# Expert results added to the chosen rows by index, tokens stored during the attention, nine expert weight buffers

## The edit

Unnormalised rows of a batch go to the output from inside the attention, in parts of 512 KB, before GpSimd normalises them in `U`. The scaling back, the dense gates and the dense final pass are gone. The 2 x 8 picked rows of each of 128 (batch, expert) pairs are gathered back from the output by index; the token numbers of all pairs are spread over the partitions through TensorE, and for each slot k VectorE builds a 128 x 128 matrix of shares (which pair adds what to which slot), so that a token picked by several experts gets the sum in each of its slots. Sixteen small matmuls and adds follow, and sixteen stores by index; slots that repeat a token already served get an index out of bounds, which is dropped. The expert weights have nine buffers: in `V`, in `U` (whose contents are no longer needed) and in the logits of q = 0.

```diff
+        share = AF[1][:, 0:2048].rearrange("p (q n) -> p q n", q=2)
...
-        VG = V[:].rearrange("p (c k x) -> p c k x", c=4, k=2)
-        W1B = VG[:, :, 0, :].rearrange("p c (e h) -> p c e h", e=EG)
-        W2B = VG[:, :, 1, :].rearrange("p c (e k o) -> p c e k o", e=EG, k=4)
+        WB = [V[:, 0:4096], V[:, 4096:8192], V[:, 8192:12288], Uf[:, 0:4096], Uf[:, 4096:8192], V[:, 12288:16384],
+              Uf[:, 8192:12288], Uf[:, 12288:16384], Af[:, 0:4096]]
+        NWB, NWS = len(WB), 5
+        W1B = [w[:, 0:2048].rearrange("p (e h) -> p e h", e=EG) for w in WB]
+        W2B = [w[:, 2048:4096].rearrange("p (e k o) -> p e k o", e=EG, k=4) for w in WB]
...
+            def store_tokens(b, j):
+
+                if b >= 2 and j == 0:
+                    sp.wait_ge(sem(f"tokens_out{b % 2}"), 16 * 4)
+                sp.wait_ge(sem("os_ev"), 16 * b + 4 * j + 4)
+                i = NT * b + 8 * j
+                sp.dma_start(out_nat[:, i:i + 8, :], U[:, i:i + 8, :]).then_inc(sem(f"tokens_out{b % 2}"), 16)
...
             def load_experts(g):
                 e = slice(EG * g, EG * g + EG)
-                sp.dma_start(W1B[:, g % 4], io["L1_ffn_weight1"][e, 0:D, :].rearrange("e d h -> d e h")).then_inc(sem(f"ew_in{g % 4}"), 16)
-                sp.dma_start(W2B[:, g % 4].rearrange("p e k o -> p e (k o)"),
-                             io["L1_ffn_weight2"][e, 0:HID, :].rearrange("e (p k) o -> p e (k o)", k=4)).then_inc(sem(f"ew_in{g % 4}"), 16)
-
+                if g >= NWS:
+                    sp.wait_ge(sem(f"ew_in{g % NWS}"), 32 * (g // NWS))
+                sp.dma_start(W1B[g % NWB], io["L1_ffn_weight1"][e, 0:D, :].rearrange("e d h -> d e h")).then_inc(sem(f"ew_in{g % NWS}"), 16)
+                sp.dma_start(W2B[g % NWB].rearrange("p e k o -> p e (k o)"),
+                             io["L1_ffn_weight2"][e, 0:HID, :].rearrange("e (p k) o -> p e (k o)", k=4)).then_inc(sem(f"ew_in{g % NWS}"), 16)
+
+            for b in range(2):
+                turn_keys(b + 1)
+                for j in range(4):
+                    store_tokens(b, j)
+            turn_keys(3)
+            store_tokens(2, 0)
+            store_tokens(2, 1)
             store_rows(0)
+            store_tokens(2, 2)
             store_rows(1)
             sp.wait_ge(sem("st_mm"), UB * 3)
             load_experts(0)
+            store_tokens(2, 3)
+            store_tokens(3, 0)
             store_rows(2)
+            store_tokens(3, 1)
+            store_tokens(3, 2)
             sp.wait_ge(sem("pv_mm"), NU)
             load_experts(1)
+            store_tokens(3, 3)
             load_experts(2)
             store_rows(3)
-            sp.wait_ge(sem("gate_ready"), 1)
-            for g in range(3, NG):
-                if g >= 4:
-                    sp.wait_ge(sem("e2_mm"), g - 3)
+            sp.wait_ge(sem("rows_out0"), 16 * 8)
+            sp.wait_ge(sem("g_mm"), 16)
+            load_experts(3)
+            load_experts(4)
+            sp.wait_ge(sem("lg_mm"), 16)
+            load_experts(5)
+            sp.wait_ge(sem("rows_out1"), 16 * 8)
+            load_experts(6)
+            load_experts(7)
+            sp.wait_ge(sem("gexp_ready"), 1)
+            sp.wait_ge(sem("spot_ready"), 1)
+            load_experts(8)
+            for g in range(NWB, NG):
+                sp.wait_ge(sem("e2_mm"), g - NWB + 1)
                 load_experts(g)
-            for q, t, n in out_parts:
-                sp.wait_ge(sem("fin_ready"), 16 * q + (t + n) // 2)
-                for b in range(2 * q, 2 * q + 2):
-                    i = T * b + t
-                    sp.dma_start(out_nat[:, i:i + n, :], U[:, i:i + n, :]).then_inc(sem("out_done"), 16)
-            sp.wait_ge(sem("out_done"), 16 * 2 * len(out_parts))
+            for b in range(2):
+                sp.wait_ge(sem(f"tokens_out{b}"), 16 * 8)
...
+            turn_rows(0)
+            pe.wait_ge(sem("once_dve"), MADE["place"])
+            pe.wait_ge(sem("xt_ev"), 32)
+            for q in range(2):
+                for i in range(2):
+                    mm = pe.matmul(PS[:, 2 * q + i, :], ones, spread_place[:, q, 512 * i:512 * i + 512], start=True, stop=True)
+                mm.then_inc(sem("place_mm"), 1)
+            turn_rows(1)
+            pe.wait_ge(sem("place_ev"), 2)
...
-            pe.wait_ge(sem("oe_ready"), 1)
-            pe.wait_ge(sem("gate_ready"), 2)
-            for g in range(8 * B):
-                q, t = g // 16, 2 * (g % 16)
-                if g >= 4:
-                    pe.wait_ge(sem("fin_ready"), g - 3)
-                for j in range(2):
-                    mm = pe.matmul(PS[:, g % 4, 256 * j:256 * j + 256], LG[q][:, 128 * (t + j):128 * (t + j) + 128],
-                                   outE[:, q].rearrange("p b o -> p (b o)"), start=True, stop=True)
-                mm.then_inc(sem("fin_mm"), 1)
+            pe.wait_ge(sem("once_dve"), MADE["results"])
+            for n in range(2 * TOPK):
+                q, k = divmod(n, TOPK)
+                if n >= 8:
+                    pe.wait_ge(sem("fin_ready"), n - 7)
+                pe.matmul(PS[:, n % 8, 0:D], share[:, q, 128 * k:128 * k + 128], outE[:, q, :], start=True, stop=True
+                          ).then_inc(sem("fin_mm"), 1)
...
+                    pool.wait_ge(sem(f"tokens_out{b % 2}"), 16 * 4 * (b // 2 + 1))
...
+            def gather_tokens(q):
+                for k in range(TOPK):
+                    pool.indirect_dma_start(token[q][k], None, out_rows, bass.IndirectOffsetOnAxis(orow[:, q, k:k + 1], 0)
+                                            ).then_inc(sem("token_in"), 16)
...
+            pool.wait_ge(sem("gexp_ready"), 2)
+            pool.wait_ge(sem("once_dve"), MADE["place"])
+            for b in range(2):
+                pool.wait_ge(sem(f"tokens_out{b}"), 16 * 8)
+            for q in range(2):
+                pool.iota(slot[:, q, :], [[128, TOPK]], base=0, channel_multiplier=1).then_inc(sem("slot_ready"), 1)
+                gather_tokens(q)
+            for n in range(2 * TOPK):
+                q, k = divmod(n, TOPK)
+                pool.wait_ge(sem("fin_ready"), n + 1)
+                pool.indirect_dma_start(out_rows, bass.IndirectOffsetOnAxis(srow[:, q, k:k + 1], 0), token[q][k], None,
+                                        bounds_check=B * TOK - 1, oob_is_err=False).then_inc(sem("out_done"), 16)
...
+            act.wait_ge(sem("spot_ready"), 2)
+            for q in range(2):
+                act.wait_ge(sem("place_mm"), q + 1)
+                act.activation(places[:, q, :], PS[:, 2 * q:2 * q + 2, :].rearrange("p b n -> p (b n)"), ACT.Copy).then_inc(sem("place_ev"), 1)
...
-            def mark_gates(q):
-                dve.wait_ge(sem("gexp_ready"), q + 1)
-                later(dve.match_replace(LG[q], topv[:, q, :], LG[q], TAKEN))
-
-            def keep_gates(q):
-                dve.scalar_tensor_tensor(LG[q], LG[q], 0.5 * TAKEN, EXL[q], ALU.is_lt, ALU.mult).then_inc(sem("gate_ready"), 1)
+            def spread_places(q):
+                for k in range(TOPK):
+                    ins = dve.tensor_scalar(spread_place[:, q, 128 * k:128 * k + 128], ident, place[:, q, k:k + 1], 128.0, ALU.mult, ALU.mult)
+                return ins
+
+            def add_share(q, k):
+
+                x = share[:, q, :] if k == 0 else spread_place[:, q, :]
+                later(dve.tensor_scalar(x, places[:, q, :], place[:, q, k:k + 1], ptop[:, q, k:k + 1], ALU.is_equal, ALU.mult))
+                if k:
+                    later(dve.tensor_tensor(share[:, q, :], share[:, q, :], x, ALU.add))
...
-            mark_gates(1)
+            top_weights(1)
+            spread_places(0)
+            spread_places(1).then_inc(sem("once_dve"), 1)
             pooled(0)
-            keep_gates(1)
-            top_weights(1)
             weigh_rows(1)
             pooled(1)
 
+            def first_rows(q):
+
+                dve.wait_ge(sem("slot_ready"), q + 1)
+                later(dve.max_index(owner[:, q, :], place[:, q, :], places[:, q, :]))
+                later(dve.tensor_tensor(again[:, q, :], owner[:, q, :], slot[:, q, :], ALU.not_equal))
+                later(dve.scalar_tensor_tensor(srow[:, q, :], again[:, q, :], 4.0 * B * TOK, orow[:, q, :], ALU.mult, ALU.add))
...
-                if s == 0:
-                    mark_gates(0)
-                if s == 1:
-                    keep_gates(0)
+                if s < 2 * TOPK:
+                    add_share(s // TOPK, s % TOPK)
+                if s in (4, 12):
+                    first_rows(s // 8)
                 if s == 2:
                     for q in range(2):
                         later(dve.tensor_scalar(b2r[:, q, :], b2n, ersum[:, q:q + 1], None, ALU.mult))
-                if s < NG:
-                    for j in range(8 * s, 8 * s + 8):
-                        ins = dve.tensor_scalar(U[:, j, :], U[:, j, :], WS[:, 1, j:j + 1], WS[:, 0, j:j + 1], ALU.mult, ALU.add)
-                    if s == NG - 1:
```

(115 more changed lines are left out.)

## What the kernel has to compute

```python
logits = jnp.einsum('bsd,ed->bse', x, gate_w) + gate_b
probs = jax.nn.softmax(logits, axis=1)
vals, idx = jax.lax.top_k(probs.transpose(0, 2, 1), K)      # K = 8, E = 64
...
pooled = jnp.einsum('bked,bke->bed', gathered, topv)
h = jax.nn.gelu(jnp.einsum('ebd,edh->ebh', h, weight1), approximate=False)
...
out = jnp.einsum('ebh,eho->ebo', h, weight2)
...
outputs = outputs.at[jnp.arange(Bn)[:, None], flat_idx].add(weighted)
...
t = t + _L1_attn_ref(_ln_t(t), L1_attn_Wq, L1_attn_Wk, L1_attn_Wv)
t = t + _L1_ffn_ref(_ln_t(t), L1_ffn_gate_w, L1_ffn_gate_b, L1_ffn_weight1, L1_ffn_weight2)
```

## The kernel as it stood

| | before |
|---|---|
| time, median of 3 | 2003.51 us (2000.11 to 2005.36) |
| the profiled execution's own time | 1999.07 us |
| its span | 1997.2 us |
| mean granted TensorE clock | 0.935 of full speed |
| TensorE / VectorE / ScalarE / GpSimd busy | 1690.9 / 1559.1 / 1024.9 / 525.2 us |
| DMA, whole span | 110.41 MB, 55 GB/s |
| expert weight loads, 1024 KB each, issue to landing | 32, median 7.5 us |
| output stores of 512 KB, issue to landing | 12, median 4.9 us |

### One profiled run, no edit

The page is one execution under the profiler, slowest core; times in us unless marked ns, Lnnn a source line. Parts: engine busy times, 40 slices in busy tenths (PEclk is TensorE's granted clock), DMA queues, the critical chain, the costliest instruction groups (busy, mean ns, idle before and its releaser), DMA issues.

```text
span 1997.2 us, 30446 instructions
## 1 busy us (share of the span) xinstructions
PE 1690.9 (85%) x11232; PEld 1044.6 (52%) x11232; DVE 1559.1 (78%) x3120; ACT 1024.9 (51%) x1520; POOL 525.2 (26%) x601
## 2 busy tenths in 40 slices
PE   8773777899789987388999999998999999995567
PEld 8741222699689987144444444444444544452226
DVE  5786999538866589599988998789887888849635
ACT  5387000133536144377777666766667676675110
POOL 2243667100091042424740220002620030006000
PEclk9886999999799999599999999999999999998679
DMA  6560363000000041000100020001210110003696
GB/s 169 217 152 22 77 131 78 1 1 2 1 1 1 1 133 44 3 1 1 32 12 1 11 33 1 1 1 22 64 43 1 43 43 1 1 24 124 216 328 174
DMA packets 130897, 110.41 MB, mean 55 GB/s; under 512 B 39744, under 2 KB 108736, under 8 KB 130208
## 3 DMA queue, kind: packets, MB, share of 16 engines
q1 hardware_dynamic: 130240, 107.41, 19.0%
q0 software_dynamic: 512, 1.05, 0.2%
HBM read 81.32 MB, written 20.83 MB: 51 GB/s over the span
## 4 chain that ended last, share of the span: by engine, by line
PE 59%; DVE 19%; ACT 8%; issue 7%; DMA 4%; POOL 2%; SPq 1%; POOLq 0%; DVEq 0%; ACTq 0%
PE PS L510 5%; PE PS L512 5%; PE PS L511 5%; PE PS L529 5%; PE PS L530 5%; PE PS L531 5%; PE PS L1428 4%; PE PS L1437 4%; DVE U L1130 4%; PE PS L492 4%; ACT V L1644 3%; PE PS L1355 3%; DMA V<-in_L_ffn_weight 3%; PE PS L1580 3%; DVE MI L905 2%
## 5 line engine op out<-in xcount | busy, mean ns | idle before, releaser
L742 ACT ACTIVATE Z<-PS,MI 128x1024 f32<-128x1024 f32 (+2 forms) x288 | 300.1, 1042 | 257.5 <-PE PS L512 220.8
L925 DVE TENSOR_TENSOR DB<-Z 128x1024 f16<-128x1024 f32 (+2 forms) x288 | 332.8, 1156 | 95.5 <-ACT Z L745 52.7
L905 DVE TENSOR_REDUCE MI<-PS 128x1 f32<-128x512 f32 (+2 forms) x576 | 356.9, 640 | 38.2 <-PE PS L492 21.7
L745 ACT ACTIVATE Z<-PS,MI 128x1024 f16<-128x1024 f32 (+2 forms) x288 | 298.3, 1036 | 0.0
L1130 DVE TENSOR_TENSOR U<-A,PS 128x1408 f32<-128x1408 f32 x108 | 166.2, 1615 | 1.6 <-PE PS L1546 1.6
L687 POOL TENSOR_SCALAR Z<-U,Z 128x128 f32<-128x128 f32 x104 | 65.3, 640 | 364.5 <-PE PS L531 243.2
L670 POOL TENSOR_SCALAR U<-U,Z 128x128 f32<-128x128 f32 x128 | 72.0, 578 | 325.8 <-DVE MI L957 325.8
L1142 POOL TENSOR_TENSOR U<-A,U 128x1408 f32<-128x1408 f32 x36 | 113.8, 3190 | 88.4 <-DVE MI L1906 33.4
L1552 PE MATMUL PS<-U 128*32 128x352 f32 x1152 | 111.0, 482 | 0.1
L529 PE MATMUL PS<-Z,A 128*128 128x512 f16 (+3 forms) x288 | 104.5, 363 | 5.7 <-ACT CST L753 5.7
L529 PE MATMUL PS<-Z,V 128*128 128x512 f16 (+3 forms) x288 | 104.5, 363 | 4.0 <-ACT CST L753 4.0
(11 more groups left out here) (429 smaller groups left out, 3722.9 us busy)
## 6 DMA issues: line engine op xcount, KB each, us to landing
V<-in_L_ffn_weight SPq DMA_DIRECT2D x32, 1024.0 KB, 7.5
A<-x_planes SPq DMA_DIRECT2D x24, 528.0 KB, 9.3
U<-in_x SPq DMA_DIRECT2D x16, 512.0 KB, 4.0
V<-in_x SPq DMA_DIRECT2D x4, 2048.0 KB, 13.8
Z<-in_x SPq DMA_DIRECT2D x16, 512.0 KB, 4.5
token_rows<-U SPq DMA_DIRECT2D x16, 512.0 KB, 3.2
U<-e_planes SPq DMA_DIRECT2D x48, 132.0 KB, 7.2
out<-U SPq DMA_DIRECT2D x12, 512.0 KB, 4.9
```

Of the source, the lines that this page charges most:

```text
L742: act.activation(EX32[u % 2][:, 0:w], s, ACT.Exp, scale=SCALE / (QUP * KUP), bias=pb).then_inc(sem("ex_ev"), 1)
L745: act.activation(EHI[u % 3][:, 0:w], s, ACT.Exp, scale=SCALE / (QUP * KUP), bias=pb).then_inc(sem("hi_ev"), 1)
L905: dve.tensor_reduce(bm[:, g % 2, t, k:k + 1], PS[:, 4 + chunk_no[c] % 2, 0:w], AX.X, ALU.max).then_inc(sem("ch_ev"), 1)
L925: dve.tensor_tensor(ELO[u % 3][:, 0:w], EX32[u % 2][:, 0:w], EHI[u % 3][:, 0:w], ALU.subtract).then_inc(sem("lo_ev"), 1)
```

## A guess before measuring

The prediction took the last 140 us as a chain of row gather, expert loop bound through its weight loads, and final pass with store. Terms -37 - 9 + 3 = -43 us gave 1959 us, range 1940 to 1978.

## On the chip

The kernel now needs 2.8% less time.

The changed kernel takes 1945.55 us (median of 4, 1941.3 to 1946.83) against 2002.57 us of the kernel before, measured together. The ratio is 0.9717, 95% interval 0.9699 to 0.9735: 57 us or 2.8% faster. The forecast was 1959 us in a range of 1940 to 1978.

The account below looks back on a forecast made before the run.

Parts of the forecast that it names:

- three terms of the forecast's sum: Behind the attention: expert loop -37 us, end -9 us, contention with the row gather plus spreading matmuls +3 us; sum -43 us.
- The expert loop: Nine groups loaded ahead, tenth requested about 10 us in, seven groups in 45 us, 10 us to results: 37 us earlier.
- the tenth group's request: In the expert loop: the tenth group's load is requested when the first has been used, about 10 us in.
- VectorE's gate passes and token scaling: Work removed behind the attention: two mark and keep pairs of 4.4 us each and 34.1 us of token scaling.
- The end: After the results: sixteen indirect stores in 20 to 25 us, 28 us in all against 37, 9 us saved.
- The row gather ahead of the loop: Before the expert loop: early expert loads share the DMA engines with the critical row gather, 2 us back.
- the spreading matmuls: The small matmuls that spread the places were to cost another 1 us.
- The rival, a starved TensorE at two batch starts: In the attention: in-order store queue delays next batch's keys, 28 us at each of two starts, 2016 us; slower given 0.04.

## Looking back

### Why the prediction was right, and by which terms it was off

The forecast was 43 us faster; measured were 57 us, inside the range and in the direction forecast. (Taken from 2003.51 us, 43 us less are 1960.5 and not 1959.) All three terms of the forecast's sum were off to the same side: by 5.3 us in the expert loop, 1.7 at the end, and 7.7 ahead of the loop, where it had the direction wrong.

The main cause, nearly three fifths of the gain, is the nine weight buffers: with the buffers set back to four in the changed kernel the expert loop (from the first expert product to the first of the small final products) takes 93.5 us in place of 60.6, and the time is 1978.17 us in place of 1945.55.

**The expert loop, forecast 37 us shorter.** It got 42.3 us shorter, 102.9 to 60.6. The mechanism was right: groups loaded ahead leave fewer loads for the loop. The forecast's steps were the tenth group's request 10 us after the pooled rows, seven remaining groups in 45 us, and 10 us from the last landing to the results. Measured from the first expert product, the request came after 6.8 us (1859.15), the last landing 44.4 us later (1903.6), and the results 9.3 us after that (1912.9). So the mis-sized term is the first one, 10 us for 6.8; counting from 1858 where the old loop began at 1857.0 makes up another microsecond. That the 45 us came out is luck, as two errors in it cancel. The rate was 363 GB/s over the loop's loads (1852 to 1904 us) and not 330. And more than seven groups were left: 16.2 MB moved in these 44.4 us, against 14.7 MB for seven groups, because the last of the nine groups ahead were still on their way and token gathers ran too. The 330 GB/s came from a loop where each load had to wait for a used buffer. From 1867 to 1950 us the old loop moved 304 GB/s on average, with stretches of 2 us between 16 and 405; the engines stood all but still between loads. With a standing queue they moved 371 to 386 GB/s.

**VectorE's gate passes and token scaling, listed as removed work.** In a ring of four buffers such passes are dear. In the old kernel, one more pass of 4.4 us in front of the first groups made the loop 4.4 us longer. In the changed kernel with four buffers, two passes of 4.4 us (maxima whose result is not used, in the old passes' place) made it 5.1 us longer. With nine buffers the same two passes cost 1.6 us in the loop. Their removal is worth little by itself once the loads run ahead; most of the gain can be booked on the buffers alone, 36.4 us (98.6 to 62.2) with the passes in and 32.9 (93.5 to 60.6) with them out. The scaling's 34.1 us were replaced by about 2 us of shares a group; that swap alone was not tried.

**The end, forecast 9 us shorter.** It got 10.7 us shorter, 37.3 to 26.6. The forecast had 28 us: 1 ahead, 20 to 25 for sixteen stores by index, about 5 for the last to land. Measured were 2.1 from the first final product to the first store, 20.3 for the stores at 0.98 and 0.30 us each, and 4.2 behind them. The 1.28 us that it took as the upper price of a store was the mean of twelve gathers, one of which took 4.82 us, with a median of 0.94. With eight of the stores left out the stretch from the first store to the end of the span shrank by 10.9 us, so their issue on GpSimd is what sets the end.

**The row gather ahead of the loop, forecast 3 us longer for contention and the spreading matmuls.** This step failed: the stretch got 4.7 us shorter. From the last indices to the first expert product it is 21.0 us before and 17.1 after; the other 0.8 us came ahead of the indices. What the forecast missed stood in the same row as that 1.28 us. In the old kernel one VectorE pass over 128 x 4096 with two SBUF operands held GpSimd's last gather instruction for 3.9 us, 4.82 for 0.94, and the changed kernel has no such pass there. The Trainium skill, "SBUF — State Buffer", section "Who interferes with whom", says that a VectorE instruction with two SBUF inputs contends with a GpSimd instruction that reads SBUF; the trace agrees, with 4.82 us beside this pass and 0.94 to 0.95 beside a pass of the same length that reads one input of full length.

The contention with the weight loads was real, but it was no new cost. In the changed kernel a gather lands 6 us after its issue (median) and not 2.5, and with four buffers it is 2.6. For the one gather that something waits for, the last, the old kernel paid the same: it landed 4.6 us after its instruction's end, beside the fourth group's load, and 4.6 us after it in the changed kernel. With the pass moved behind the gather in the old kernel, which moved that load as well, it was 1.6 us, and the way from the indices to the first expert product fell from 21.0 to 14.2 us. So of these 6.8 us the change won the instruction's 3.9 and kept the load's 2.9. That the 2.9 us are the load's is read from the times; the pass and the load were not moved one without the other.

The spreading matmuls, counted at 1 us, cost nothing on this kernel's path: they ended at 1848.8, before the last gathered rows came at 1849.9. With four buffers, where the rows came sooner, the path ran through them, and the stretch took 15.1 us.

**The rival, a starved TensorE at two batch starts.** It didn't occur. The last two batches start between 1300 and 1600 us, and TensorE was busy there for 285.53 us in the changed kernel and 285.41 before. Over the first 1797 us it was 1565.8 and 1565.1 us.

What stays open: how the 4.3 us, by which the old loop was still longer than the changed kernel's with four buffers and both passes, divide among the earlier load of the fourth group and the scaling; whether the attention's stores would cost anything at another place in the sync engine's list; and how the loop would do with six or seven buffers.

### What to carry to other kernels

A ring of buffers in which each load waits for a use turns a delay of the user into a delay of the later loads (here 4.4 us of 4.4 in one kernel, 5.1 of 8.8 in another), and its measured bandwidth is that of the ring and not of the DMA engines. When only some groups are loaded ahead, count the bytes that are still on their way when the loop starts. Before pricing prefetch, look for stretches in which the DMA engines idle ahead of the loop and ask which dead memory could take the loads; here the residual tensor became free once the output was stored early and only chosen rows were corrected by index. A mean over a few instructions can hide the one that matters: look at its longest, too. When GpSimd issues gathers that something waits for, look at what VectorE runs in the same microseconds, and at which loads the sync engine starts then; and when the issue of small indirect stores ends the kernel, their count is the price, here 1.28 to 1.29 us each.

### What the runs showed of the hardware

A SCALAR_TENSOR_TENSOR over 128 x 4096 f32 from SBUF stretched an indirect gather's instruction from 0.95 to 4.82 us; a MATCH_REPLACE8 of the same length and size left four gather instructions at 0.94 to 0.95. In the changed kernel TENSOR_TENSOR passes of 1.23 us with two SBUF operands run beside the token gathers, and single gather instructions grow to 1.35 and 1.65 us:

```profile
1859.63 1.35 POOL L764 DMA_INDIRECT Z<-out,Z  x1 [0.30 <-issue]
1861.29 0.96 POOL L764 DMA_INDIRECT Z<-out,Z  x1 [0.30 <-issue]
1862.56 1.12 POOL L764 DMA_INDIRECT Z<-out,Z  x1 [0.30 <-issue]
1863.98 1.65 POOL L764 DMA_INDIRECT Z<-out,Z  x1 [0.30 <-issue]
```

Loads of 1 MB from HBM reached 386 GB/s over 18 us (1870 to 1888) with several queued. A load's time from issue to landing then says little: the medians by destination are 11.3 and 15.6 us in the changed kernel against 7.5 before, in a loop that was 42 us shorter.
